# A decoder layer on one core: weight quantisation eight steps earlier with half the output slots, and the softmax denominator's copy one unit later

### What is the reference?

```python
x = x + self_attention(layernorm(x))     # 16 heads of 128, window 128, low-rank q, rope, rms norm, sinks,
                                         # grouped output product out_w1, then out_w2
x = x + cross_attention(layernorm(x))    # 16 query heads of 32, 4 key heads, ctx of 1024 tokens, ALiBi, mask
x = x + ffn(layernorm(x))                # gate, up [2048, 512] and down [512, 2048]

def weight_quant(w):                     # of each of the three ffn weights
    scale = 1.0 / clip(mean(abs(w)), 1e-5)
    return clip(round(w * scale), -1, 1) / scale

def cross_attention(h):                  # per head
    p = exp(scores - max)
    return (p @ V) / sum(p)
```

### What does the change do?

All four steps of the quantisation (second load, round and clip, finish, store) run eight steps earlier, and the bf16 result has two slots in place of four, with two semaphores. The queue waits for the last stores, and fetches for cross-attention, at step 44 and not 52. In cross-attention the copy of the denominators out of PSUM, done in the first unit of head c for head c - 2, is done in the second, just ahead of the numerator's addition.

```diff
-        f_quant = shared[:, 6144:8192].bitcast(BF16).rearrange("p (s n) -> p s n", s=4)
+        f_quant = shared[:, 6144:7168].bitcast(BF16).rearrange("p (s n) -> p s n", s=2)
...
-        f_stored = [sem(f"f_stored{j}") for j in range(4)]
+        f_stored = [sem(f"f_stored{j}") for j in range(2)]
...
-                sp.dma_start(ffn_quant[k // 8, :, k % 8 * 1024:(k % 8 + 1) * 1024], f_quant[:, k % 4, :]).then_inc(f_stored[k % 4], 16)
+                sp.dma_start(ffn_quant[k // 8, :, k % 8 * 1024:(k % 8 + 1) * 1024], f_quant[:, k % 2, :]).then_inc(f_stored[k % 2], 16)
...
-                if 0 <= c - 26 < FFN_CHUNKS:
-                    store_quant(c - 26)
-                if 0 <= c - 22 < FFN_CHUNKS:
-                    load_raw(c - 22)
+                if 0 <= c - 18 < FFN_CHUNKS:
+                    store_quant(c - 18)
+                if 0 <= c - 14 < FFN_CHUNKS:
+                    load_raw(c - 14)
...
-                if c == 52:
-                    for j in range(4):
-                        sp.wait_ge(f_stored[j], 16 * (FFN_CHUNKS // 4))
+                if c == 44:
+                    for j in range(2):
+                        sp.wait_ge(f_stored[j], 16 * (FFN_CHUNKS // 2))
...
-                if 0 <= c - 24 < FFN_CHUNKS:
-                    k = c - 24
+                if 0 <= c - 16 < FFN_CHUNKS:
+                    k = c - 16
                     act.wait_ge(f_raw_in[k % 2], 16 * (k // 2 + 1))
                     act.wait_ge(f_scale_ready, k // 8 + 1)
...
-                if 0 <= c - 24 < FFN_CHUNKS:
-                    k = c - 24
+                if 0 <= c - 16 < FFN_CHUNKS:
+                    k = c - 16
                     act.wait_ge(f_round_ready, k + 1)
-                    if k >= 4:
-                        act.wait_ge(f_stored[k % 4], 16 * (k // 4))
-                    act.activation(f_quant[:, k % 4, :], f_raw[:, k % 2, :], ACT.Relu, scale=-1.0, bias=f_clip[:, :])\
+                    if k >= 2:
+                        act.wait_ge(f_stored[k % 2], 16 * (k // 2))
+                    act.activation(f_quant[:, k % 2, :], f_raw[:, k % 2, :], ACT.Relu, scale=-1.0, bias=f_clip[:, :])\
...
-                if 0 <= c - 25 < FFN_CHUNKS:
-                    k = c - 25
+                if 0 <= c - 17 < FFN_CHUNKS:
+                    k = c - 17
                     dve.wait_ge(f_clip_ready, k + 1)
-                    dve.tensor_scalar(f_quant[:, k % 4, :], f_quant[:, k % 4, :], 2.0, 1.0, ALU.min, ALU.subtract).then_inc(f_quant_ready, 1)
+                    dve.tensor_scalar(f_quant[:, k % 2, :], f_quant[:, k % 2, :], 2.0, 1.0, ALU.min, ALU.subtract).then_inc(f_quant_ready, 1)
...
-            def sums(k):
+            def numerator(k):
                 j, G = k % HPG, k // HPG
                 dve.wait_ge(pv_done, 4 * k + 4)
                 if j == 0 and G >= 2:
                     dve.wait_ge(aT_ready, G - 1)
                 dve.tensor_copy(den[j * DH:(j + 1) * DH, G % 2, :], ps_o[k % 2][2 * DH:3 * DH, :]).then_inc(den_copied, 1)
-
-            def numerator(k):
-                j, G = k % HPG, k // HPG
                 dve.wait_ge(o_copied, k + 1)
...
-                if r == 0 and c >= 2:
-                    sums(c - 2)
                 if r == 1 and c >= 2:
                     numerator(c - 2)
...
-            sums(HEADS - 1)
             numerator(HEADS - 1)
```

### Where does the old version spend its time?

How to read it: one execution, slowest core, us unless ns; L and a number is a source line. 1 busy time by engine, 2 the same in 40 slices (tenths; PEclk the granted TensorE clock), 3 DMA queues, 4 the chain that set the end, 5 groups by cost and what they waited for, 6 DMA issues and landing times. The chain is left out here.

```text
span 1637.7 us, 23910 instructions
## 1 busy us (share of the span) xinstructions
PE 1554.8 (95%) x7487; PEld 1070.9 (65%) x7520; DVE 1225.5 (75%) x2240; ACT 1186.3 (72%) x1962; POOL 1270.5 (78%) x1138
## 2 busy tenths in 40 slices
PE   8899999999999988999999999999999868999996
PEld 3478777877787755666666666666666426666664
DVE  2489989878877756788977888778878556777765
ACT  2355556777755435999999889989999737878875
POOL 0387787787777714899999999999999828888880
PEclk9999999999999998999999999999999989999999
DMA  7324241333430105111311041102203030100100
GB/s 243 108 65 100 71 92 57 109 123 113 119 115 13 33 23 157 53 45 25 111 42 59 23 122 40 33 20 61 57 13 129 33 115 1 40 27 26 33 14 26
DMA packets 57190, 110.24 MB, mean 67 GB/s; under 512 B 9244, under 2 KB 13596, under 8 KB 56682
## 3 DMA queue, kind: packets, MB, share of 16 engines
q1 hardware_dynamic: 55488, 107.64, 22.0%
q10 hardware_dynamic: 1578, 1.07, 0.2%
HBM read 71.26 MB, written 18.88 MB: 55 GB/s over the span
## 5 line engine op out<-in xcount | busy, mean ns | idle before, releaser
L1380 POOL TENSOR_TENSOR x_p_lo<-x_p,x_p_hi 128x1024 fp32r<-128x1024 f32 x256 | 606.0, 2400 | 58.4 <-ACT x_p_hi L1176 35.3
L1311 DVE TENSOR_REDUCE x_maxes<-x_ps_a 128x1 f32<-128x1024 f32 x252 | 307.0, 1218 | 115.3 <-PE x_ps_a L1465 111.9
L1149 ACT ACTIVATE x_p<-x_ps_b,x_any_valid 128x1024 f32<-128x1024 f32 x256 | 285.1, 1114 | 54.2 <-PE x_ps_b L1445 49.6
L1176 ACT ACTIVATE x_p_hi<-x_p 128x1024 fp32r<-128x1024 f32 x256 | 271.2, 1059 | 6.3
L1445 PE MATMUL x_ps_b<-x_Q,x_K 103*128 103x512 f32 x512 | 217.1, 505 | 13.3 <-ACT x_p L1149 11.1
L1499 PE MATMUL x_ps_o<-x_p_hi,x_V 128*96 128x512 f32 x512 | 209.6, 409 | 5.0 <-POOL x_p_lo L1380 5.0
L1500 PE MATMUL x_ps_o<-x_p_lo,x_V 128*96 128x512 f32 x512 | 202.1, 395 | 0.0
L1465 PE MATMUL x_ps_a<-x_K,x_Q 99*128 99x512 f32 x504 | 165.0, 408 | 4.3 <-POOL x_Q L1369 2.8
L440 ACT ACTIVATE a_aT_hi<-a_ps_a 128x512 fp32r<-128x512 f32 x64 | 38.2, 598 | 175.5 <-PE a_ps_a L723 142.4
L1445 PEld LDWEIGHTS x_ps_b<-x_Q,x_K 103*128 103x128 f32 x512 | 87.2, 190 | 106.7 <-issue 57.9
L451 ACT ACTIVATE a_work<-a_ps_s,a_neg_max,a_q_r 128x128 f32<-128x128 f32 x256 | 114.1, 466 | 4.8 <-DVE a_neg_max L546 4.8
(11 more groups left out here) (263 smaller groups left out, 3997.0 us busy)
## 6 DMA issues: line engine op xcount, KB each, us to landing
shared<-in_L_ffn_w_gate SPq DMA_DIRECT2D x16, 512.0 KB, 4.2
shared<-in_L_ffn_w_up SPq DMA_DIRECT2D x16, 512.0 KB, 4.1
shared<-in_L_ffn_w_down SPq DMA_DIRECT2D x16, 512.0 KB, 4.2
shared<-in_ctx SPq DMA_DIRECT2D x8, 1024.0 KB, 7.2
x_scratch<-rows SPq DMA_DIRECT2D x31, 256.0 KB, 2.0
x_Q<-x_q_hi SPq DMA_DIRECT2D x112, 64.0 KB, 2.0
shared<-in_L_attn_out_w SPq DMA_DIRECT2D x6, 1024.0 KB, 7.9
ffn_quant<-shared SPq DMA_DIRECT2D x24, 256.0 KB, 4.4
```

What stands on the lines that cost most here:

```text
L1149: act.activation(p[:, v % 3, :, :], ps_b[:, :, :], ACT.Exp, scale=any_valid[:, b % 2:b % 2 + 1]).then_inc(exp_ready, 1)
L1176: act.activation(p_hi[:, r], p[:, v % 3], ACT.Copy).then_inc(hi_ready, 1)
L1311: dve.tensor_reduce(out=maxes[:, c % 2, 3 + r:4 + r], in_=scores_bank(n)[:, :, :], axis=mybir.AxisListType.XY, op=ALU.max).then_inc(max_re ...
L1380: pool.tensor_tensor(out=p_lo[:, v % 3], in0=p[:, v % 3], in1=p_hi[:, r].bitcast(F32), op=ALU.subtract).then_inc(lo_ready, 1)
```

### How long did it take before?

| what | before |
|---|---|
| time, median of 3 | 1640.17 us (1639.58 to 1640.55) |
| profiled execution, time and span | 1639.58 us, span 1637.7 us |
| TensorE busy | 1554.8 us, 95% |
| GpSimd busy | 1270.5 us, 78% |
| VectorE busy | 1225.5 us, 75% |
| ScalarE busy | 1186.3 us, 72% |
| mean granted TensorE clock | 0.989 |

### What was predicted before the run?

TensorE was taken to bound self-attention, so earlier quantisation cost 0 us; in cross-attention, +3 us for the fuller second unit and -2 us for the lighter first summed to +1 us, giving 1641 us, range 1634 to 1650 us.

### Faster or slower?

Change in run time: +0.92%.

The kernel became slower: 1655.55 us at the median (1653.37 to 1656.93) against 1640.36 us, a ratio of 1.0092 with a 95% interval of 1.0075 to 1.011. The range forecast ended at 1650 us.

The account below looks back on a forecast made before the run.

Parts of the forecast that it names:

- The limit of self-attention: Self-attention with quantisation beside it: TensorE, busy 79.6 us or more of every 80, bounds the stage; this part sums to 0 us.
- VectorE's extra 4 us: Self-attention steps 17 to 23: VectorE gains some 4 us of work where it is busy 70.4 of 80 us.
- The store's time to land: Self-attention's quantisation: two output slots leave a store nearly one step of 8 us to land, and it needs 4.4 us.
- The fuller unit of cross-attention: VectorE's second unit of a head: the 0.69 us copy fits beside projection pieces, overruns without them; +3 us over 14 heads.
- The relief of the first unit: Cross-attention's first VectorE unit: loses 0.69 us where a validity reduction stands and the next scores waited, three times; -2 us.
- The -2 us for three heads with the validity reduction: Cross-attention: gain from the first unit losing 0.69 us beside a 1.22 us validity reduction, three times; -2 us.
- The strongest way to the other side: Cross-attention: overruns cost nothing, a third of 16.8 us of waits for maxima goes; 1635 us, chance of faster 0.2.
- the earlier fetches for cross-attention: Fetches issued earlier, at step 44 and not 52: nobody waits for them, within a part summing to 0 us.

### Why was the prediction wrong?

The prediction was no measurable change, 1641 us in a range of 1634 to 1650 us; measured were 1655.55 us. The main cause is in self-attention: quantising eight steps earlier with only two output slots makes ScalarE wait for the store of a chunk, and all else of the step waits behind it. With the quantisation part of the change alone the kernel took 8.8 us more than before. With four slots at the same early steps it took 2.6 us more, with two slots at the old steps 0.6 us more, within the uncertainty. The second cause is in cross-attention, where VectorE does the small work of a head in four units: moving the denominators' copy alone from the first unit to the second cost 5.7 us, and 1.1 us, within the uncertainty, when 11 heads were left out of it.

**The limit of self-attention.** It was said that TensorE bounds this stage, being busy for 79.6 of every 80 us, so that work moved on VectorE and ScalarE is free. The reading was right for work, and VectorE's extra 4 us were nearly harmless: with four slots 2.6 us were lost in all, where 0 was said. It did not hold against a wait. ScalarE and VectorE run each step in program order, and TensorE stands behind them within a step. When ScalarE stood still for 5.84 us ahead of one clip, TensorE's busy time from 230 to 240 us fell to 6.25 us of 10, and the 80 us around it from 79.58 to 73.62 us.

**The store's time to land. This is the step that failed.** The prediction set nearly one step of 8 us against a median landing of 4.4 us. Both terms were mis-sized, and in the same steps. VectorE had finished chunk 0 at 211.45 us, but the queue issues its store behind a second load of another chunk, which itself waits for the clip of the step before; so it left at 220.45 us and was needed at 224.48 us, 4.0 us later, not 8. And its landing took 9.8 us, which gives the wait of 5.84 us. The median came from 24 stores that all ran when no chunk was loaded for the sums any more, while the change moves the first ones among those loads. Even there the slowest had taken 9.9 us, beside the small store of the partial sums, and the next slowest 6.5 us; with four slots nobody had waited.

**What made it land late.** Two things are told apart in part. With the store issued ahead of the 512 KB load for the sums the loss fell from 8.8 to 5.4 us, and the waits of the second and third late clip from 4.3 to 1.0 us. The first wait stands beside the 0.5 KB store of a weight's partial sums, which itself needs 9.3 us; issuing that one 0.5 us behind the chunk's store, not ahead of it, changed nothing for the better: the chunk's store landed after 11.3 us, though the DMA engines moved nothing for 5.4 us just before. In all traces the 14 stores of a chunk beside such a small one took 8.4 to 11.3 us, and the other 202 at most 7.8 us. So the two go together; that the small store is the cause was not tested, as no run kept them apart. Nor was it tried to issue a chunk's store as soon as the chunk is finished, 9.0 us sooner than here.

The Trainium skill ("DMA: Bandwidth & Descriptors", section "Queues, rings and completion order") says that the increment which reports a transfer done lands only after every earlier write of the same DMA engine. The traces agree for the store behind the loads, and for the load behind the small store (9.6 us, and 5.9 us when it was ahead of it). The 11.3 us of the chunk's store that was issued ahead of the small one do not follow from it, as all packets were over some 5.4 us before it landed; what held it is open.

**The fuller unit of cross-attention.** It was said that where TensorE has projection pieces the copy of 0.69 us fits into VectorE's idle 0.8 us, and that only the units without pieces overrun, for +3 us. It was the other way round. In units without pieces the second unit starts about 0.6 us sooner than before, as the first one is lighter, and the third about 0.6 us later; the sum is nil. With pieces, each projection ends in an evacuation of 0.69 us on VectorE, which takes its result out of PSUM, and in 11 heads of 64 it falls in the second unit. There the copy is a third short operation between two maxima: the next maxima come 0.71 to 0.73 us later than before in each. Two more heads have layer-norm statistics in that unit and are delayed likewise; with the 11 heads left out they hold 0.9 of the 1.05 us that stay. Later units with slack win a part back, and 5.1 us in all remain at the end of the stage. The prediction had priced the evacuation nowhere in its sum.

**The relief of the first unit.** The -2 us for three heads with the validity reduction did not come. The second unit starts 0.7 us sooner there, and the third gives back about 0.64 us of it. A unit that gets lighter gives nothing when TensorE's next block was due later anyway: in one head VectorE only idled there for 1.50 us in place of 0.78 us.

**The strongest way to the other side**, a gain because TensorE waits less for the maxima, was wrong in sign: these waits grew from 16.8 to 40.3 us. That the earlier fetches for cross-attention find nobody waiting held: the stretch between the two stages stayed at 38.1 us.

What is left: of the 16.7 us between the profiled spans, 1.9 us lie behind cross-attention's last maxima, where nothing was changed, and the same stretch varies from 358.6 to 361.2 us between the kernels run here. Cross-attention varies too where its code is untouched: 655.6 to 657.9 us between its first and last maxima, in the traces of six kernels. So a difference of 2 us between the totals of two single traces says little. No cause was sought.

### What carries over to other kernels?

A slot can be given back if the store that frees it lands before its next writer is ready, in the stretch where it will run: count from the issue behind everything that the queue waits for (here 9.0 us after the chunk was finished), take the slowest landings beside such traffic and not the median of another stretch, and see whether the number of slots was what hid them. Before an operation is put beside another on an engine that works in program order, list everything else that can fall into that unit in any head, the occasional evacuations too, and compare the fullest unit with the gap, since a light unit ahead of it does not pay a full one back.

### What did the runs show of the hardware that was not expected?

A store of 0.5 KB, one fp32 number from each of 128 partitions, took 9.0 to 9.8 us to land in the kernel after and 8.6 to 9.8 us in the kernel before, longer than the 4.1 to 4.4 us (median) of a load of 512 KB. The one issued at 146.0 us in the kernel before had all its packets over 1.1 us later, and still landed only after 9.0 us. The Trainium skill ("DMA: Bandwidth & Descriptors", section "Rules for kernel authors") says that transfers under 64 KB pay mostly overhead; the traces agree, and show that transfers next to it land late as well: in these two kernels 9.7 to 9.9 us for a chunk's store and 9.6 to 12.8 us for a load of 512 KB issued behind it. A load issued 0.4 us ahead of it landed after 3.7 to 4.2 us.

TensorE's clock fell after the pause in the kernel after. The stretches, with the granted clock third from the end:

```profile
220.00:230.00 10.00, 10.00 (x61) 8.50 (x59) 6.89 (x17) 3.42 (x12) 6.82 (x11) 1.00 0.64 116
230.00:240.00 10.00, 6.25 (x18) 4.51 (x17) 6.52 (x16) 7.00 (x19) 6.79 (x15) 0.66 0.56 184
240.00:250.00 10.00, 9.67 (x57) 7.62 (x56) 6.91 (x16) 7.30 (x18) 6.69 (x10) 1.00 0.52 140
```

The mean of 0.66 is a mix of the two levels, 1.2 and 2.4 GHz, in the stretch in which TensorE had stood still; before and behind it the clock was full. From 234 to 239 us it was 0.50, the lower level, while TensorE was busy again from 235 us on. The 3.4 us lost from step 18 to step 19, and the 2.1 us lost in the next, hold both the wait and the slower matmuls, and the two were not separated.
